# Attention: a unit's maxima finished four score tiles early, and the next unit's first pass begun at once

### Which function is being tuned?

```python
# first (_L0_tok_ref)
logits = jnp.einsum('bhqd,bhkd->bhqk', q, k) / math.sqrt(HEAD_DIM)
attn = jax.nn.softmax(logits, axis=-1)
vals = jnp.einsum('bhqk,bhkd->bhqd', attn, v)
# second (_L1_attn_ref)
attn = jnp.einsum('bhqd,bhkd->bhqk', q, k) * SCALE
diff = pos[None, :] - pos[:, None]
diff = jnp.where(diff > 0, 0.0, diff)
alibi = diff[None, :, :] * slopes[:, None, None] * MAX_BIAS
w = jax.nn.softmax(attn + alibi[None], axis=-1)
out = jnp.einsum('bhqk,bhkd->bhqd', w, v)
# third (_L3_attn_ref)
attn = jnp.einsum('bghnd,bhsd->bghns', q, k) * scaling
attn = jax.nn.softmax(attn, axis=-1)
out = jnp.einsum('bghns,bhsd->bghnd', attn, v)
```

### What was edited?

The plan of a step now has up to three units' work. Of the first pass, NX = 2 tiles are issued two steps ahead, after the last two score tiles of the step (unit u+2); the other NI-2 tiles are spread over score tiles 0 to N2-5 or so; "mm" stands at tile N2-4 and "mt" at tile N2-3, where they stood at N2-2 and N2-1. The last value products of the unit before come at tile 1 (of the last two chunks, where there is a one-key chunk, one each at tiles 0 and 1), where both came ahead of tile 0. The output turns come at tiles 4 and 8 instead of 1 and 4 (with the bias) or 1 and 7. ScalarE's copy of the output follows the exponential of tile 1. A prologue step (-2) is added, which does only the two ahead. The slope tile SL has four buffers instead of two, and GpSimd makes the bias tables of unit u+2 in step u.

```diff
-            P0, P1 = 3 if alibi else 4, N2 - 2
-
-            def plan(do1, do2, do3):
-                out, n1 = [], 0
+            MM, LAY = N2 - 4, N2 - 3
+            TURN1, TURN2 = 4, 8
+
+            def plan(do1, dox, do2, do3):
+
+                out, n1 = [], NX
+
                 def pass1(until):
-
                     nonlocal n1
-                    while do1 and n1 < NI and n1 * (P1 - P0) < NI * (until - P0):
-                        out.append(("p1",) + items1[n1])
+                    while do1 and n1 < NI and (n1 - NX) * (MM - 0.5) < (NI - NX) * until:
+                        out.append(("p1", 1) + items1[n1])
                         n1 += 1
 
                 for s in range(N2):
                     pass1(s + 0.5)
-                    if do1 and s == P1:
+                    if do1 and s == MM:
                         out.append(("mm",))
-                    if do1 and s == P1 + 1:
+                    if do1 and s == LAY:
                         out.append(("mt",))
-                    if s == 0 and do3:
-                        out.append(("av_last",))
                     if do2:
                         out.append(("s2", s // GH, s % GH))
+                    if do3 and over and s == 0:
+                        out.append(("av_last", NC - 2))
+                    if do3 and s == 1:
+                        out.append(("av_last", NC - 1))
                     pass1(s + 1)
+                    if dox and s >= N2 - NX:
+                        out.append(("p1", 2) + items1[s - (N2 - NX)])
                     if s % GH in (1, 2) and s > GH and do2:
                         out.append(("av", s // GH - 1, s % GH - 1))
-                    if s == 1 and do3:
+                    if s == TURN1 and do3:
                         out.append(("o1",))
-                    if s == (GH if alibi else GH + 3) and do3:
+                    if s == TURN2 and do3:
                         out.append(("o2",))
                 return out
...
@@ TensorE, first pass @@
-                                ps = next_slot()
+                                ps = next_slot(1 if d == 2 and do1 and i == j == 0 else 0)
...
@@ VectorE, first pass @@
+                                if d == 2 and i == j == h == 0 and do1:
+                                    e.wait_ge(slot_used, 2 + n0 + n)
...
@@ ScalarE @@
-                    def step(u, r, pair, w, quad, n0, do1, do2, do3):
-                        for c in range(NC):
+                    def step(u, r, pair, w, quad, n0, do1, dox, do2, do3):
+                        def unload():
+                            e.wait_ge(e_used, 2 + u * NC)
+                            e.wait_ge(on_ready, u)
+                            e.activation(OU[:, :], AV[:, W0:W0 + T], ACT.Copy).then_inc(ou_ready, 1)
+
+                        if do3 and not do2:
+                            unload()
+                        for s in range(N2):
+                            c, j = s // GH, s % GH
                             c0, cn = KCH[c]
-                            if c == 0 and do3:
-                                e.wait_ge(e_used, 2 + u * NC)
-                                e.wait_ge(on_ready, u)
-                                e.activation(OU[:, :], AV[:, W0:W0 + T], ACT.Copy).then_inc(ou_ready, 1)
...
+                            if do1 and s == LAY:
+                                e.wait_ge(slot_ready, n0 + NI - NX + 2 + (4 if do3 else 0))
+                                maxima_rows(lambda out, x: e.activation(out, x, ACT.Copy), (w + 1) % NW, slot[1], *MT[1]).then_inc(slot_used, 1)
...
                                 e.activation(E[(r * NC + c) % 2 * GH + j][0:cn, :],
                                              S2[(r * N2 + s) % 2][0:cn, W0:W0 + T], ACT.Exp,
                                              scale=HD ** -0.5).then_inc(e_ready, 1)
-                        if do1:
-                            e.wait_ge(slot_ready, n0 + N1 + (4 if do3 else 0))
-                            maxima_rows(lambda out, x: e.activation(out, x, ACT.Copy), (w + 1) % NW, slot[1], *MT[1]).then_inc(slot_used, 1)
+                            if do2 and do3 and s == 1:
+                                unload()
```

More of the change, by code:

```diff
@@ L618, in stage_attn @@
                 slopes4 = st.sb("slopes4", [P, NU * GH])
-                SL = [st.sb(f"SL{r}", [P, GH]) for r in range(2)]
+                SL = [st.sb(f"SL{w}", [P, GH]) for w in range(NW)]
                 G1 = st.sb("G1", [P, GH, 2 * T - (T - QCH[-1][0])])
@@ L649, in stage_attn, with middle @@
                 tables_in = st.sem("tables_in")
+            NX = 2
+            PER = NI + 2
             def slots_before(u, mid):
                 if mid:
-                    return u * (N1 + 4) + (N1 - 4)
-                return {-1: 0, 0: N1}.get(u, NU * N1 + (u - 1) * 4)
+                    return NX + 2 * PER + (u - 1) * (PER + 4)
+                return {-2: 0, -1: NX, 0: NX + PER}.get(u, NU * PER + (u - 1) * 4)
             def steps(e, step):
[L659 to L663, removed]
+                def middle(u, m, i, more=True):
+                    step(u, m % 2, 2 * i + m // 2, m % NW, i + m // NW, slots_before(u, True), True, more, True, True)
+                step(-2, 0, -1, NW - 2, -1, slots_before(-2, False), False, True, False, False)
+                step(-1, 1, -1, NW - 1, -1, slots_before(-1, False), True, True, False, False)
+                step(0, 0, 0, 0, 0, slots_before(0, False), True, True, True, False)
                 with e.Fori(0, NU // NW - 1) as i:
@@ L666, in steps @@
                         middle(NW * i + m, m, i)
[L667 to L670, removed]
-            P0, P1 = 3 if alibi else 4, N2 - 2
-            def plan(do1, do2, do3):
-                out, n1 = [], 0
+                middle(NU - 3, 1, NU // NW - 1)
+                middle(NU - 2, 2, NU // NW - 1, False)
+                step(NU - 1, 1, NU // 2 - 1, NW - 1, NU // NW - 1, slots_before(NU - 1, False), False, False, True, True)
+                step(NU, 0, NU // 2, 0, NU // NW, slots_before(NU, False), False, False, False, True)
+            MM, LAY = N2 - 4, N2 - 3
+            TURN1, TURN2 = 4, 8
+            def plan(do1, dox, do2, do3):
+                out, n1 = [], NX
                 def pass1(until):
                     nonlocal n1
-                    while do1 and n1 < NI and n1 * (P1 - P0) < NI * (until - P0):
-                        out.append(("p1",) + items1[n1])
+                    while do1 and n1 < NI and (n1 - NX) * (MM - 0.5) < (NI - NX) * until:
+                        out.append(("p1", 1) + items1[n1])
                         n1 += 1
@@ L769, in _, with next_slot @@
                     e.wait_ge(own, 2)
-                    def step(u, r, pair, w, quad, n0, do1, do2, do3):
+                    def step(u, r, pair, w, quad, n0, do1, dox, do2, do3):
                         n = 0
                         r1 = 1 - r
-                        w1 = (w + 1) % NW
-                        quad1 = quad + (1 if w == NW - 1 else 0)
-                        def next_slot():
+                        def next_slot(both=0):
                             nonlocal n
-                            e.wait_ge(slot_used, n0 + n + 1)
+                            e.wait_ge(slot_used, n0 + n + 1 + both)
                             n += 1
@@ L801, in values @@
                                 m.then_inc(e_used, 1)
-                        for what, *x in plan(do1, do2, do3):
+                        for what, *x in plan(do1, dox, do2, do3):
                             if what == "p1":
-                                i, j, h = x
+                                d, i, j, h = x
                                 q0, qn = QP[i]
+                                w1 = (w + d) % NW
                                 if i == j == h == 0:
-                                    e.wait_ge(loaded[w1], LD * (quad1 + 1))
+                                    e.wait_ge(loaded[w1], LD * (quad + (w + d) // NW + 1))
                                 if i == NQ - 1:
@@ L890, in step @@
                             if what == "av_last":
-                                for c in range(NC - 1 - over, NC):
-                                    values(u - 1, r1, c, 0)
-                                    values(u - 1, r1, c, 1)
+                                values(u - 1, r1, x[0], 0)
+                                values(u - 1, r1, x[0], 1)
                     steps(e, step)
@@ L931, in step @@
                                         e.sem_inc(g_used, 1)
-                                        e.wait_ge(g_ready, NB * (u + 1) + NB)
+                                        e.wait_ge(g_ready, NB * (u + d) + NB)
                                     ps = next_slot()
@@ L951, in step @@
                                         e.sem_inc(g_used, 1)
-                                    e.wait_ge(g_ready, NB * (u + 1) + j + 1)
+                                    e.wait_ge(g_ready, NB * (u + d) + j + 1)
```

(48 more changed lines are left out.)

### What does the profiler show before the change?

How to read it: one execution, slowest core, us unless ns; L and a number is a source line. 1 busy time by engine, 2 the same in 40 slices (tenths; PEclk the granted TensorE clock), 3 DMA queues, 4 the chain that set the end, 5 groups by cost and what they waited for, 6 DMA issues and landing times. The chain is left out here.

```text
span 3365.2 us, 48204 instructions
## 1 busy us (share of the span) xinstructions
PE 2481.9 (74%) x13164; PEld 1414.5 (42%) x13165; DVE 1823.3 (54%) x4471; ACT 1047.5 (31%) x1909; POOL 544.7 (16%) x495
## 2 busy tenths in 40 slices
PE   6688868766628487878799997645597367888697
PEld 3233335544325133333466665424365233333354
DVE  3577745532245478788455554995122446566442
ACT  3355542211111244444312211102132134455343
POOL 0000000140040344444100000332401300000111
PEclk9799988778758678787899998866699589699899
DMA  6322103022143311110000002000211342111000
GB/s 218 93 53 50 41 26 123 27 70 78 59 131 94 91 37 35 33 36 19 26 1 1 0 1 100 0 0 26 80 56 47 88 131 49 40 44 36 4 0 25
DMA packets 137639, 174.06 MB, mean 52 GB/s; under 512 B 20103, under 2 KB 120119, under 8 KB 136471
## 3 DMA queue, kind: packets, MB, share of 16 engines
q1 hardware_dynamic: 111702, 143.94, 15.0%
q0 software_dynamic: 13824, 16.93, 1.9%
q10 hardware_dynamic: 11968, 11.54, 1.0%
HBM read 108.21 MB, written 64.05 MB: 51 GB/s over the span
## 5 line engine op out<-in xcount | busy, mean ns | idle before, releaser
L1055 ACT ACTIVATE stage_E<-stage_S 128x513 f32<-128x513 f32 x800 | 470.2, 600 | 559.6 <-PE stage_S L885 283.2
L826 PE MATMUL stage_slot<-stage_KS,stage_QS 96*128 96x512 bf16 x768 | 340.8, 445 | 184.6 <-DMA stage_KS<-k_parts 71.1
L961 DVE TENSOR_REDUCE stage_mx<-stage_slot 128x1 f32<-128x512 f32 x512 | 326.9, 686 | 84.0 <-PE stage_slot L826 79.0
L885 PE MATMUL stage_S<-stage_QS,stage_KS 104*128 104x257 bf16 (+1 forms) x1536 | 317.4, 298 | 17.6 <-ACT stage_E L1055 13.2
L796 PE MATMUL stage_AV<-stage_E,stage_VG 128*32 128x257 f32 (+1 forms) x3072 | 274.5, 446 | 14.7 <-ACT stage_E L1055 13.9
L2229 PE MATMUL stage_gu<-stage_xT,FW 128*128 128x342 f32 x816 | 255.8, 457 | 0.0
L826 PEld LDWEIGHTS stage_slot<-stage_KS,stage_QS 96*128 96x128 bf16 x768 | 78.7, 103 | 403.1 <-DVE stage_mx L961 136.2
L957 DVE CUSTOM_DVE_ANT_0 stage_scr<-stage_slot,stage_G 128x512 f32<-128x512 f32 x256 | 171.9, 688 | 55.4 <-PE stage_slot L826 31.0
L885 PEld LDWEIGHTS stage_S<-stage_QS,stage_KS 104*128 104x128 bf16 x1536 | 132.3, 102 | 148.7 <-issue 54.5
L2229 PEld LDWEIGHTS stage_gu<-stage_xT,FW 128*128 128x128 f32 x816 | 156.4, 193 | 68.8 <-issue 3.5
L1098 POOL TENSOR_SCALAR stage_G<-ATW,stage_SL 128x969 f32<-128x969 f32 x64 | 173.6, 2712 | 13.3 <-POOL stage_G L1098 7.5
(11 more groups left out here) (295 smaller groups left out, 4035.8 us busy)
## 6 DMA issues: line engine op xcount, KB each, us to landing
stage_VG<-v_rows SPq DMA_DIRECT2D x48, 256.0 KB
stage_xs<-x_slots SPq DMA_DIRECT2D x44, 256.0 KB, 2.7
y_slots<-stage_ys ACTq DMA_DIRECT2D x44, 256.0 KB, 2.2
v_rows<-stage_vs SPq DMA_DIRECT2D x48, 228.0 KB
x_slots<-stage_zero SPq DMA_DIRECT2D x1, 10240.0 KB, 32.0
q_parts<-stage_part SPq DMA_DIRECT2D x36, 256.5 KB, 3.7
k_parts<-stage_part SPq DMA_DIRECT2D x36, 256.5 KB, 4.4
stage_QS<-q_parts SPq DMA_DIRECT2D x48, 192.4 KB
```

What stands on the lines that cost most here:

```text
L826: e.matmul(ps[0:qn, :], QS[w1][0:R0, j, q0:q0 + qn], KS[w1][0:R0, j, K0:K0 + 512], start=True, stop=True).then_inc(slot_ready, 1)
L885: m = e.matmul(tile[0:cn, W0 + h0:W0 + h0 + hw], KS[w][0:R1, j, c0:c0 + cn], QS[w][0:R1, j, h0:h0 + hw], start=True, stop=True)
L961: e.tensor_reduce(mx[0:qn, i, j, 0:1], ps[0:qn, :], AX.X, ALU.max).then_inc(slot_used, 1)
L1055: e.activation(E[(r * NC + c) % 2 * GH + j][0:cn, :], S2[(r * N2 + s) % 2][0:cn, W0:W0 + T], ACT.Exp, scale=HD ** -0.5).then_inc(e_ready, 1)
```

### How fast was the old version?

| what | value |
|---|---|
| time, median of 3 runs | 3356.61 us (3338.86 to 3361.05) |
| profiled execution, its own time | 3367.07 us |
| its span in the profile | 3365.2 us |
| TensorE matmul busy | 2481.9 us (74%) |
| VectorE busy | 1823.3 us (54%) |
| ScalarE busy | 1047.5 us (31%) |
| GpSimd busy | 544.7 us (16%) |
| mean granted TensorE clock | 0.843 |
| exponentials (L1055), 800 of 600 ns | 470.2 us, idle before them 559.6 us |
| first-pass matmuls (L826), 768 of 445 ns | 340.8 us |
| row maxima without bias (L961), 512 of 686 ns | 326.9 us |
| row maxima with bias (L957), 256 of 688 ns | 171.9 us |

### Did it help?

New time over old: 1.0144, so slower.

The changed kernel takes 3409.69 us (median of 4 runs, 3398.99 to 3414.83) against 3355.63 us before (3338.86 to 3361.05): a ratio of 1.0144, 95% interval 1.0105 to 1.0183. It is slower: the medians are 54 us apart, 1.6%, a little more than the ratio on record.

The account below looks back on a forecast made before the run. TensorE's own work was taken as the floor. Gains of 1.4, 1.5 and 1.4 us a unit, sixteen times 4.3 us, made 69 us, less a longer prologue about 66: 3290 us, 3240 to 3345 in 8 of 10.

Parts of the forecast that it names:

- That TensorE and VectorE idle at the boundary, and that the order could fill it.: First softmax stage's boundary: in 5.20 us VectorE works 1.93 and TensorE 4.12 us; two first-pass tiles go in there.
- 1.4 was forecast: First softmax-attention stage: predicted gain of 1.4 us a unit, from a unit of 19.85 us.
- The forecast's own row: Profile row of a first-stage boundary: in the 5.20 us from 257.30 VectorE works 1.93 us, TensorE 4.12 us.
- close to full: Between unit boundaries: TensorE and VectorE feed each other through two score slots and stay nearly fully busy.
- The floor is TensorE's own work: Three softmax-attention stages: TensorE's busy time bounds a unit, so at most 3.4, 5.5 and 3.8 us could go.
- 4.3 us for the three together: Three softmax-attention stages, 16 units each: gains of 1.4, 1.5 and 1.4 us a unit, 69 us in all.
- almost no work: Whole change: it adds and removes hardly any work, only moving maxima and first-pass tiles; no size given.
- That the next unit's first score tiles no longer wait.: Unit boundary: maxima finish four tiles early, so these tiles need not wait for ScalarE's maxima copy (1.02 us).
- The rival named in the prediction: Biased stage: lower clock and stalled exponentials give back 2 us a unit, others gain nothing, about 3390 us; over 1% slower 0.06.
- denser TensorE work: Rival's clock reason, biased stage: more closely packed TensorE work might lower the granted clock further, from 0.77.

### Why was the prediction wrong?

The forecast was 3290 us, 66 us less than before; the kernel took 3409.69 us, 54 us more.

**Main cause.** The stage with the position bias has 37.8 of the 44.6 us by which the profiled span grew, 2.6 us a unit, and two things make them, about half each. First, the new order leaves TensorE idle longer in each unit: at the same granted clock, 0.76 to 0.78, a unit took 30.6 us instead of 29.3 us with TensorE's busy time equal, and with useless TensorE work added to both kernels the units that ran at full clock took 30.74 and 29.54 us. Second, it leaves TensorE longer at the low level of its clock, about 290 us of the stage instead of 190 us (mean clock 0.70 instead of 0.79), so that the same matmuls were busy for 35.2 us more (357.8 to 393.0 us). That this costs time is shown by the same useless work: it raised the clock to 0.94 in the new order and to 0.92 in the old one, and lengthened the stage by 6.8 us in the new order and by 41.6 us in the old one.

**One wait behind part of it.** The first score tile of a unit waited for every earlier use of the two first-pass slots, and the two tiles put ahead had joined them. With that one wait shortened the kernel took 3388.29 instead of 3409.69 us, and a unit of the third stage at full clock 21.80 instead of 23.97 us (21.73 before the change). The biased stage gained 15.3 us by it: ScalarE stood 12.1 us instead of 38.6 us at its boundaries for the value products behind that score tile, and the clock was 0.74 instead of 0.70. Which share is whose was not taken apart.

Point by point:

- *That TensorE and VectorE idle at the boundary, and that the order could fill it.* Not shown, even where time was gained. The first stage gained 8.5 us, a mean unit going from 20.15 to 19.51 us (the spacing of first exponentials): 0.6 us, where 1.4 was forecast. A unit at full clock gained only 0.3 us (19.85 to about 19.54), and TensorE's idle time in such a unit stayed at 3.4 us. The forecast's own row could have said so: in the 5.20 us around a boundary of the first stage TensorE was idle for 1.08 us of the unit's 3.4, so most of its idle time lay elsewhere, and 1.4 us was more than the boundary had. TensorE and VectorE were not "close to full" between boundaries either (TensorE 12.3 of 14.7 us, VectorE 12.8).
- *"The floor is TensorE's own work": less than half of each unit's idle time gained, 4.3 us for the three together, with no term for anything that grows.* This is the step that failed, in both halves. In the biased stage TensorE's idle time at an equal clock grew by about 1.5 us a unit instead of shrinking by 1.5 us, and in the third stage at full clock a unit grew by 2.2 us instead of shrinking by 1.4 us. And the busy time, held fixed as the floor, grew by 35.2 us over the biased stage. At a clock between the two levels the busy time depends on the order.
- *That "almost no work" is added.* Right: the number of matmuls is the same. But the first output turn was moved from a place where both first-pass slots were free into the first pass, which uses them. With the late value products, output copy and turns alone, in nearly the old order of everything else, the kernel took 3422.32 us, slower than the whole change; which of these parts costs how much was not tested.
- *That the next unit's first score tiles no longer wait.* They stopped waiting for the maxima's copy and began to wait for the tiles ahead, through a count over all uses of the first-pass slots. The diff leaves that line as it was; its meaning changed with what stands before it.
- *The rival named in the prediction*, the biased stage giving back 2 us a unit for about 3390 us, came nearest: 2.64 us a unit (28.79 to 31.43). Half of its reason held, a wait that stalls the exponentials, though not the wait for the maxima; the other half had its sign reversed. It feared denser TensorE work; the falls of the clock shown came after stretches with about half of TensorE's time idle, and adding matmuls raised it from 0.70 to 0.94. So its nearness is luck in part.

What stays open is which piece of the order costs how much of the clock, and which pieces beside that wait make the added idle time of the biased stage. Without the tiles ahead the biased stage had a clock of 0.75, with values and turns back at their place 0.73, with the late parts alone 0.71: each is below the 0.79 of the old order, and they don't add up. The clock falls no oftener in the new order (26 times in the stage, 30 before), it stays low longer; why is not shown. That the first pass, now spread thinner, leaves fewer stretches without a pause is a guess, and one stay at the low level went on through 6.7 us without a pause.

### What carries over to other kernels?

Where a stage's granted clock lies between its two levels, TensorE's busy time is a result of the order, not a floor: look at the stretches before a fall and before a rise, at how long each stay at the low level lasts, and ask what a reordering does to them. Sums over a stage mix the clock with the waits, so compare units that ran at the same clock: a total of idle time that stays the same can hide waits that grew. Before counting on a gap, read how much idle time it holds. When work is moved across a boundary, read again each wait that counts over a shared resource, and keep rare users of a small ring of buffers out of its busy stretch.

### What did the runs show of the hardware?

- The clock fell though no pause of TensorE in the stretch before it was long: in the third stage 0.36 to 0.75 us each, 1.86 of 3.40 us busy in all; in the 56 falls of the biased stage, old and new order, none in the 3.40 us before was over 1.5 us. "TensorE: Matmul & The Clock Gate" of the Trainium skill advises, in its section on why this matters for kernels, to avoid idle gaps of several microseconds; here much shorter ones, close together, were enough.
- At the low level TensorE was busy for 27.42 of 30.70 us, 6.70 us of them in one stretch without a pause, and the clock stayed there; elsewhere it rose after 3.40 of 3.40 us.
- About 6 us of useless matmuls a unit (estimated from the spacing of TensorE's 512-column matmuls at full clock, 0.21 to 0.22 us: 0.61 us for two that overlap, 0.39 us for one) lengthened the biased stage by 6.8 us in the new order, and by 41.6 us in the old one; the stretch holds 15 units' worth of them, about 90 us.
